# A fused two-layer decoder with routed experts: fixed first expert blocks, routing by pairs of tiles, and small VectorE work moved or joined

### What does this kernel compute?

```
x += attn0(ln(x))        # ternary weights, int8 activations, rms norm and rotation of q and k, 16 heads on 4 kv heads, causal
x += xattn0(ctx, ln(x))  # cross attention with 16 heads and a key mask
x += moe(ln(x))          # 8 experts 128 -> 512 -> 128, silu gate, top 2 per token
x += attn1(ln(x))        # linear causal attention (cumulated k v), scaled by exp(-n)
x += match(ln(x), ctx)   # the context row with the largest cosine similarity
x += ffn1(ln(x))         # 128 -> 512 -> 128, fixed point, piecewise linear GELU
```

### What was edited?

1. **Fixed first blocks.** In each group the first 8 of the 15 units are one for each expert: unit j < 8 holds rows 0 to 127 of expert j's region and loads expert j's weights. W and X of these units take constant addresses and no longer wait for the table; X still waits for the scatters. The table covers the other 7 units, counting the tiles of each expert beyond its first. `spread` has five steps more. The "sp" list has W:0 and W:1 ahead of the mask rows, W:2 and W:3 behind them.
2. **Routing by pairs.** `route`, `rank` and `slots` run for two tiles, four times in all; a rank also counts the earlier tiles of the group. A scatter waits for its own pair's slots.
3. **Epsilons on GpSimd.** `moments` ends with bn_aggr; `deviation` adds the epsilon on GpSimd, waits for it and takes the power. So in all 24 jobs and the pair stages; in the match GpSimd also forms D times the variance.
4. **Output scales on GpSimd.** `osc` multiplies ygam by two masks with the weights' alpha and adds the two columns; `update` waits for it. `yq` waits for the scale four jobs earlier.
5. **Joined maxima.** `shift` takes one maximum over 1024 columns.
6. **Rotation ahead of its scale.** `rotC` multiplies by cosine and sine and adds before the rms power is known; `rotB` then only scales, two instructions.
7. **Order.** All five lists are written anew. The clearing of textv and vn goes behind rstd:2. The tensor list has 96 fillers instead of 88. In the new vector list:

The core of the diff (a line of "..." marks what is left out):

```diff
-        scat:4 scat:5 scat:6 scat:7 rstd:14 rstd:15 bias:12 bias:13 bias:14 bias:15 h:0 h:1 prstd:2 h:2 h:3 h:4 h:5 h:6 h:7
+        scat:0 scat:1 scat:2 scat:3 scat:4 scat:5 osc:9 scat:6 rstd:13 scat:7 osc:10 osc:11 rstd:14 bias:12 bias:13 rstd:15
+        h:0 bias:14 h:1 h:2 bias:15 h:3 h:4 h:5 prstd:2 h:6 h:7 h:8 h:9 h:10 h:11 scat:8 scat:9 h:12 h:13 h:14 prstd:3 h:15
+        h:16 h:17 scat:10 scat:11 h:18 h:19 h:20 h:21 scat:12 scat:13 scat:14 scat:15 h:22 h:23 h:24 h:25 h:26 h:27 h:28 h:29
...
-        krows:0 W:0 W:1 X:0 X:1 X:2 W:2 W:3 X:3 X:4 X:5 W:4 W:5 W:6 X:6 X:7 X:8 X:9 Y:0 Y:1 Y:2 Y:3 W:7 Y:4 Y:5 W:8 W:9 X:10
-        X:11 X:12 X:13 W:10 W:11 W:12 X:14 W:13 Y:6 Y:7 W:14 W:15 Y:8 Y:9 Y:10 Y:11 X:15 Y:12 W:16 X:16 X:17 Y:13 Y:14 W:17
-        X:18 X:19 W:18 W:19 X:20 X:21 X:22 X:23 W:20 W:21 X:24 X:25 Y:15 W:22 Y:16 W:23 W:24 Y:17 Y:18 X:26 Y:19 W:25 W:26
+        W:0 W:1 krows:0 W:2 W:3 X:0 X:1 X:2 X:3 X:4 X:5 W:4 W:5 X:6 Y:0 X:7 X:8 Y:1 Y:2 W:6 X:9 W:7 W:8 W:9 X:10 Y:3 Y:4 X:11
+        X:12 X:13 W:10 X:14 Y:5 Y:6 Y:7 W:11 W:12 W:13 W:14 Y:8 Y:9 Y:10 Y:11 W:15 X:15 X:16 W:16 X:17 Y:12 Y:13 Y:14 X:18
+        W:17 X:19 X:20 W:18 W:19 W:20 X:21 X:22 X:23 X:24 W:21 W:22 Y:15 Y:16 Y:17 W:23 W:24 Y:18 Y:19 Y:20 X:25 X:26 W:25
...
             def weights_in(u):
                 g, j = UNIT[u]
-                sp.wait_ge(C["tab_ready"], g + 1)
                 if u >= WB:
                     sp.wait_ge(C["down_mm"], u - WB + 1)
-                row = sp.value_load(tab[g][0:1, 0, j:j + 1], min_val=0, max_val=(E - 1) * P)
+                if j < E:
+                    sp.dma_start(wbuf[:, u % WB, :], d["w"][j * P:j * P + P, :]).then_inc(w_loaded[u % WB], 16)
+                    return
+                sp.wait_ge(C["tab_ready"], g + 1)
+                row = sp.value_load(tab[g][0:1, 0, j - E:j - E + 1], min_val=0, max_val=(E - 1) * P)
                 sp.dma_start(wbuf[:, u % WB, :], d["w"][bass.ds(row, P), :]).then_inc(w_loaded[u % WB], 16)
 
             def rows_in(u):
                 g, j = UNIT[u]
-                sp.wait_ge(C["tab_ready"], g + 1)
                 sp.wait_ge(scattered[g], 16 * 2 * SIZE[g])
                 if u >= WB:
                     sp.wait_ge(C["xgT_mm"], u - WB + 1)
-                row = sp.value_load(tab[g][0:1, 1, j:j + 1], min_val=0, max_val=E * REGION - P)
+                if j < E:
+                    sp.dma_start(xg[:, u % WB, :], d["xg"][g][j * REGION:j * REGION + P, :]).then_inc(xg_loaded[u % WB], 16)
+                    return
+                sp.wait_ge(C["tab_ready"], g + 1)
+                row = sp.value_load(tab[g][0:1, 1, j - E:j - E + 1], min_val=0, max_val=E * REGION - P)
...
+            steps = [0]
+
+            def settle(ins):
+
+                steps[0] += 1
+                ins.then_inc(pool_step, 1)
+                pool.wait_ge(pool_step, steps[0])
+
+            def deviation(tt):
+
+                settle(nc.gpsimd.tensor_scalar(powed[:, 0, tt], mv[:, tt, 1], LN_EPS, None, ALU.add))
+                return power(rstd[:, tt], powed[:, 0, tt], minus_half)
...
-                pool.wait_ge(C["slot_ready"], g + 1)
+                pool.wait_ge(C["slot_ready"], t // 2 + 1)
...
+            def out_scale(n):
+                b = n % DEEP
+                pool.wait_ge(S["y_scaled"], nth(n, "A") + 1)
+                pool.wait_ge(tabs_ready, 1)
+                if n >= DEEP:
+                    pool.wait_ge(S["x_updated"], n - DEEP + 1)
+                settle(nc.gpsimd.tensor_tensor(oscale[:, b, :], ygam[:, b, :], own[:, :], ALU.mult))
+                nc.gpsimd.tensor_tensor(oscale[:, b, 0:1], oscale[:, b, 0:1], oscale[:, b, 1:2], ALU.add).then_inc(S["out_scale"], 1)
...
+                nc.gpsimd.tensor_scalar(powed[:, 1, tt], mv[:, tt, 1], float(D), None, ALU.mult)
+                deviation(tt)
...
+            def rank(q):
+
+                g = GROUP[2 * q]
+                t = 2 * q - FIRST[g]
+                fill("Mp", (C["rank_took"], q + 1))
+                pe.wait_ge(C["hot_ready"], q + 1)
                 pe.wait_ge(tabs_ready, 1)
-                n = SIZE[g] * E
-                mm(Mp[:, 0:n], before_b[:, :], hot_b[g][:, :], start=True, stop=False, skip_group_check=True)
-                for s_ in range(1, SIZE[g]):
-                    mm(Mp[:, s_ * E:n], ones_b[:, :], hot_b[g][:, 0:n - s_ * E], start=False, stop=s_ == SIZE[g] - 1,
+
+                def chosen_in(i):
+                    return hot_b[g][:, i * E:i * E + E]
+
+                mm(Mp[:, 0:2 * E], before_b[:, :], hot_b[g][:, t * E:t * E + 2 * E], start=True, stop=False, skip_group_check=True)
+                for i in range(t):
+                    mm(Mp[:, 0:2 * E], ones_b[:, :], chosen_in(i).unsqueeze(1).to_broadcast([P, 2, E]), start=False, stop=False,
                        skip_group_check=True)
-                for t in range(SIZE[g]):
-                    ins = mm(Mp[:, n:n + E], ones_b[:, :], hot_b[g][:, t * E:t * E + E], start=t == 0, stop=t == SIZE[g] - 1,
-                             skip_group_check=True)
+                ins = mm(Mp[:, E:2 * E], ones_b[:, :], chosen_in(t), start=False, stop=True, skip_group_check=True)
+                if q == LAST[g]:
+                    for i in range(SIZE[g]):
+                        ins = mm(Mp[:, 2 * E:3 * E], ones_b[:, :], chosen_in(i), start=i == 0, stop=i == SIZE[g] - 1,
+                                 skip_group_check=True)
                 ins.then_inc(C["rank_mm"], 1)
...
-                link(ins)
-                tt = slice(tiles[0], tiles[-1] + 1)
-                return v.tensor_scalar(powed[:, 0, tt], mv[:, tt, 1], LN_EPS, None, ALU.add)
+                return ins
...
+                link(v.tensor_tensor(own[:, 0:1], before_tok[:, 64:65], alphas[:, 3:4], ALU.mult))
+                link(v.tensor_tensor(own[:, 1:2], alphas[:, 3:4], own[:, 0:1], ALU.subtract))
...
+                v.tensor_tensor(m1[:, :, :], qk, cgain[:, :, :], ALU.mult)
+                swapped = qkv[:, b, :].rearrange("p (s u c) -> p s u c", u=2, c=HD // 2)[:, :, ::-1, :]
+                link(v.tensor_tensor(rot[:, b, :, :].rearrange("p s (u c) -> p s u c", u=2), swapped,
+                                     sgain[:, :, :].rearrange("p s (u c) -> p s u c", u=2), ALU.mult))
+                v.tensor_tensor(rot[:, b, :, :], rot[:, b, :, :], m1[:, :, :], ALU.add).then_inc(S["turned"], 1)
...
+            def rotate_c(n):
...
+                r = rms[:, b, 1, :]
+                v.tensor_tensor(qkpad[:, b, 0:16, 0:HD], rot[:, b, 0:16, :], r[:, 0:16].unsqueeze(2).to_broadcast([P, 16, HD]), ALU.mult)
...
-                for r in range(2):
-                    at = mpad[:, i % 2, :, AUG].rearrange("p (c r e) -> p c r e", c=2, r=2)
-                    ins = v.tensor_reduce(at[:, :, r, :], sc[:, 8 * r:8 * r + 8, :].rearrange("p (c e) k -> p c e k", c=2), X, ALU.max)
+                at = mpad[:, i % 2, :, AUG].rearrange("p (c r e) -> p r c e", c=2, r=2)
+                ins = v.tensor_reduce(at, sc.rearrange("p (r c e) k -> p r c e k", r=2, c=2), X, ALU.max)
...
-                    for a in range(2):
-                        o = slice(64 * a, 64 * a + 64)
-                        ins = v.tensor_tensor(small[o, 3:4], ygam[o, b, a:a + 1], alphas[o, 3:4], ALU.mult)
-                    link(ins)
-                    v.scalar_tensor_tensor(x[:, t, :], AC[:, 0:D], small[:, 3:4], x[:, t, :], ALU.mult, ALU.add)\
+                    dve.wait_ge(S["out_scale"], nth(n, "A") + 1)
+                    v.scalar_tensor_tensor(x[:, t, :], AC[:, 0:D], oscale[:, b, 0:1], x[:, t, :], ALU.mult, ALU.add)\
                         .then_inc(S["x_updated"], 1)
...
+            def route(q):
+
+                g = GROUP[2 * q]
+                tt = slice(2 * q - FIRST[g], 2 * q - FIRST[g] + 2)
+                dve.wait_ge(C["lg_in"], q + 1)
                 if g:
+                    dve.wait_ge(C["rank_mm"], FIRST[g] // 2)
+                top(g, 0, tt)
+                link(v.scalar_tensor_tensor(base[g][:, 1, tt, :], hot[g][:, 0, tt, :], -3.0e38, base[g][:, 0, tt, :], ALU.mult, ALU.add))
+                top(g, 1, tt)
+                v.tensor_tensor(hot_b[g][:, tt.start * E:tt.stop * E].rearrange("p (t e) -> p t e", e=E), hot[g][:, 0, tt, :],
+                                hot[g][:, 1, tt, :], ALU.add).then_inc(C["hot_ready"], 1)
+
+            def slots(q):
+
+                g = GROUP[2 * q]
+                tt = slice(2 * q - FIRST[g], 2 * q - FIRST[g] + 2)
+                dve.wait_ge(C["rank_mm"], q + 1)
+                ins = v.tensor_tensor(place[g][:, tt, :], Mp[:, 0:2 * E].rearrange("p (t e) -> p t e", e=E),
+                                      ebase.unsqueeze(1).to_broadcast([P, 2, E]), ALU.add)
+                if q == LAST[g]:
+                    link(ins)
+                    ins = v.tensor_scalar(tiles_of[:, :], Mp[:, 2 * E:3 * E], 1.0, 1.0 / P, ALU.max, ALU.mult)
+                ins.then_inc(C["rank_took"], 1)
```

(22 more changed lines are left out.)

278 lines of the change are left out of this document (128 added, 150 removed).

### What did one profiled run look like?

How to read it: one execution, slowest core, us unless ns; L and a number is a source line. 1 busy time by engine, 2 the same in 40 slices (tenths; PEclk the granted TensorE clock), 3 DMA queues, 4 the chain that set the end, 5 groups by cost and what they waited for, 6 DMA issues and landing times.

```text
span 350.3 us, 11308 instructions
## 1 busy us (share of the span) xinstructions
PE 288.3 (82%) x4176; PEld 225.1 (64%) x4176; DVE 236.8 (68%) x796; ACT 187.0 (53%) x531; POOL 143.8 (41%) x179
## 2 busy tenths in 40 slices
PE   1858999999998879999895879999986487997464
PEld 1324676667666569999784868999975256864243
DVE  3887688988868765426835137734676999676784
ACT  1599834457432416455442347774538297634571
POOL 8199041326403725235684377513551832012000
PEclk9978999999999989999999899999999579999768
DMA  8940000000000537647884686446630100000001
GB/s 266 402 184 1 10 5 3 2 4 5 3 2 12 174 113 248 222 145 255 263 249 124 220 276 200 157 153 205 209 123 16 38 24 17 18 6 0 0 0 32
DMA packets 19767, 38.41 MB, mean 110 GB/s; under 512 B 2152, under 2 KB 13032, under 8 KB 19584
## 3 DMA queue, kind: packets, MB, share of 16 engines
q1 hardware_dynamic: 17504, 34.59, 29.8%
q0 software_dynamic: 1024, 2.10, 2.0%
q10 hardware_dynamic: 1184, 1.00, 0.9%
HBM read 29.88 MB, written 7.73 MB: 107 GB/s over the span
## 4 chain that ended last, share of the span: by engine, by line
PE 54%; DVE 12%; issue 11%; DMA 9%; ACT 9%; POOL 4%; POOLq 0%; SPq 0%; ACTq 0%; DVEq 0%
PE FU L555 11%; PE OA L564 5%; PE OA L741 5%; PE FU L682 4%; PE Sp L667 3%; DMA xg<-xall,slot 3%; DMA keyT<-yg,home 3%; ACT keyT L981 2%; PE Sp L682 2%; DMA text<-in_ctx 2%; PE OA L770 2%; PE Mp L858 2%; POOL xg L482 2%; PE OA L781 1%; PE Mp L710 1%
## 5 line engine op out<-in xcount | busy, mean ns | idle before, releaser
L555 PE MATMUL FU<-xgT,wbuf 128*128 128x128 f32 x480 | 65.1, 284 | 4.5 <-DVE hh L1446 3.2
L460 POOL TENSOR_TENSOR hh<-hh,uu 128x256 f32<-128x256 f32 x60 | 43.1, 733 | 59.3 <-DVE hh L1446 59.0
L555 PEld LDWEIGHTS FU<-xgT,wbuf 128*128 128x128 f32 x480 | 59.6, 197 | 6.5 <-DMA wbuf<-in_w 3.7
L454 POOL TENSOR_TENSOR rstd<-powed,minus_half 128x1 f32<-128x1 f32 (+1 forms) x36 | 22.0, 612 | 75.5 <-DVE powed L1122 61.9
L1446 DVE SCALAR_TENSOR_TENSOR hh<-th,FU 128x256 f32<-128x256 f32 x60 | 24.7, 420 | 41.3 <-ACT uu L886 40.9
L454 POOL TENSOR_TENSOR rms<-rms,minus_half 128x20 f32<-128x20 f32 x8 | 29.2, 3649 | 24.3 <-DVE rms L1216 24.3
L896 ACT ACTIVATE th<-FU 128x256 f32<-128x256 f32 x60 | 23.2, 387 | 23.8 <-PE FU L555 23.3
L564 PE MATMUL OA<-wbuf,hh 128*128 128x128 f32 x240 | 33.6, 284 | 1.8 <-ACT ys L886 1.3
L564 PEld LDWEIGHTS OA<-wbuf,hh 128*128 128x128 f32 x240 | 30.1, 197 | 3.1 <-ACT ys L886 1.5
L886 ACT ACTIVATE uu<-FU 128x256 f32<-128x256 f32 x60 | 23.3, 389 | 0.0
L973 ACT ACTIVATE keys<-Qp,params,consts 128x128 f32<-128x128 f32 x64 | 23.2, 483 | 0.0
(11 more groups left out here) (264 smaller groups left out, 678.1 us busy)
## 6 DMA issues: line engine op xcount, KB each, us to landing
wbuf<-in_w SPq DMA_DIRECT2D x30, 768.0 KB, 4.6
xg<-zeros SPq DMA_DIRECT2D x2, 2048.0 KB, 15.7
xg<-xg SPq DMA_DIRECT2D x30, 64.0 KB, 3.1
yg<-ys SPq DMA_DIRECT2D x30, 64.0 KB, 2.9
params<-in_params SPq DMA_DIRECT2D x1, 1503.5 KB, 10.2
x<-in_x ACTq DMA_DIRECT2D x1, 512.0 KB, 4.6
text<-in_ctx SPq DMA_DIRECT2D x1, 512.0 KB, 7.1
out<-x SPq DMA_DIRECT2D x4, 128.0 KB, 1.8
```

Of the source, the lines that this page charges most:

```text
L454: return nc.gpsimd.tensor_tensor(o, base, exponent[:, 0:o.shape[1]], ALU.pow)
L460: nc.gpsimd.tensor_tensor(hh[:, u % NB, :], hh[:, u % NB, :], uu[:, u % NB, :], ALU.mult)\
L555: ins = mm(FU[:, v % 2, 256 * part + P * i:256 * part + P * i + P], wbuf[:, u % WB, c:c + P], xgT[:, u % 2, :], start=True, stop=True)
```

### How long did it take before?

| | |
|---|---|
| median of 3 runs | 354.57 us (353.76 to 356.07) |
| the profiled execution | 352.06 us, span 350.3 us |
| busy in the span | PE 288.3, PEld 225.1, DVE 236.8, ACT 187.0, POOL 143.8 us |
| instructions | PE 4176, DVE 796, ACT 531, POOL 179 |
| DMA | 38.41 MB, 30 weight loads of 768 KB |

### What was predicted before the run?

TensorE was taken as the bound, with slack only at the experts' entry and the passage between groups. Terms -3 - 6 - 0.5 + 1 + 0 = -8.5 us gave 346 us from the median, own range 341 to 350, 8-in-10 range 337 to 353.5.

### Did it help?

Run time went down by 3.8%.

The changed kernel takes 340.82 us (median of 4 runs, 340.05 to 343.7), the kernel before 355.32 us on the same chip (353.76 to 361.6): a ratio of 0.962 with a 95% interval of 0.954 to 0.970. A second series gave 340.88 us and 0.965 (0.955 to 0.976). Single runs of the kernel before lie between 346.4 and 361.6 us over the four series, so each ratio here, those of the experiments to the kernel before too, is formed from the faster, undisturbed runs of both kernels alone. The profiled execution took 341.06 us, span 339.3, against a span of 350.3 before: 11.0 us less. The sum of the prediction for such an execution was -8.5. So of the 5.2 us between 346 and 340.8 only 2.5 lie in what the two profiles show.

A forecast was written before the change was run, and what follows sets the result against it.

The forecast's parts named there:

- all of it comes through: Rival: both starts earlier with the faster landing and the slack gained whole, -15.2 us, 339.4 us; chance 0.21.
- Both stretches named: TensorE's slack: entry into the experts, 100 to 130 (10.8 us), and passage from group 0 to 1, 170 to 200.
- The signs named: First gate_up at 123 to 125, group 0's last scatter near 115, TensorE over 8 us busy per 10 from 170 to 200.
- Routing by pairs, group 0: Entry into the experts: four scatters left instead of eight, gate_up 0 earlier by 4.8 us, 3 reaching the end.
- Early weights: First eight blocks' weights without the table: gain 0 by itself, up to 2.7 us if the last scatter lands faster.
- Routing by pairs, group 1: Passage to group 1: last scatter about 4.0 us earlier, gain 6 us, bounds 4.0 and 8.7.
- The reason given for W:15: Passage to group 1: W:15 stands ahead of X:15, so the weights are no longer stuck behind the rows.
- VectorE's relief: Work taken off VectorE, mostly in attention jobs up to 110, counted as -0.5 us (0 to -3).
- my net of -4.4: VectorE's work: small steps removed against routing steps added, net -4.4 us, its sum falling from 236.8 to about 232.
- The added routing steps: VectorE: 8.2 us of routing steps added, 5 of them between gates, counted as +1 us (0 to +3).
- GpSimd's small add: Epsilon steps on GpSimd: 0.15 us plus 0.07 of wait, as on VectorE, so 0 on each chain.
- The slower rival: In-order queues meet the new waits; if rstd:13 comes at 120 or later, +6 us, 360 us; chance 0.08.

The follow-up runs named there:

- after_again: The changed kernel unaltered, profiled a second time as the yardstick of the experiments: 340.88 us.
- scat7_first: Changed kernel with the last scatter of group 0 (scat:7) issued ahead of rstd:13 on GpSimd: 341.64 us in one run.
- late_scat0: Changed kernel with group 0's eight scatters waiting for the slots of both pairs: 348.08 us.
- late_weights2: Changed kernel with the fixed blocks' weights waiting for the table again, W:0 and W:1 ahead of X:0, W:2 and W:3 behind X:2: 344.81 us.
- thin_fill: Changed kernel without the 17 filler matmuls between rank:1 and xgT:0 in TensorE's list: 346.35 us.
- late_scat1: Changed kernel with group 1's eight scatters issued in one block after the slots of all four tiles: 345.42 us.
- w15_early: Changed kernel with W:15 ahead of the stores Y:8 to Y:11 in SyncE's list: 342.48 us.
- eps_back: Changed kernel with the epsilon additions and the product D times variance back on VectorE: 341.26 us.
- small_back: Changed kernel with epsilons, D times variance, output scales and the two half maxima back on VectorE: 343.01 us.
- late_weights: Changed kernel with the fixed blocks' weights waiting for the table again, W:0 to W:3 behind the mask rows and ahead of X:0: 349.52 us.
- maxima_back: Changed kernel with the row maximum split into two halves again: 341.18 us.

### Why was the prediction right, point by point?

**The number.** 340.8 is inside the range for 8 in 10, but just outside the forecast's own 341 to 350, and 1.4 us from the rival "all of it comes through" (339.4) against 5.2 from the forecast. Both gains that were forecast are in the traces, but the size is nearer to the rival's. That the wider range held it is owed to the rival being in that range, and in part to luck: 2.7 of the 5.2 us come from how far the median of the kernel before lay above its profile.

**Where the gain could lie: right.** Both stretches named were the ones that gained, and TensorE's own work stayed. The signs named were there: gate_up 0 at 123.4, the last scatter of group 0 at 114.56, 9.65, 8.12 and 8.49 us busy from 170 to 200, scatters of 3.9 us behind slots:3, and a tail of 82.3 us.

**Routing by pairs, group 0: mechanism right, size under the measured.** scat:7 was foreseen at 114.5, with rstd:13 due at the same time; the trace has 114.56 and 113.79. From there I gave 4.8 us to the start of gate_up 0 and 3 to the end. The trace has 5.2 and 3.9. The term is 0.9 too small in size by this profile and 2.2 by after_again's, so the allowance for attention work that moves behind the start was right only to that. But its reason was incomplete: I wrote that the rows alone hold the entry, and counted only the scatters' shift. The rows came 8.65 us earlier and TensorE did not follow; tile 13's attention work took the rows' place as the bound, which scat7_first shows.

**Early weights: the step that failed.** I set them at 0 by themselves, on the ground that TensorE did not wait for weights before. Taking them back cost 8.6 us with four loads ahead of X:0 and 3.9 in the order of the kernel before, with two. What they free is the row load: 9.32 and 6.55 us behind weights in the two chains above, against the page's median of 1.9 us for a row load in the kernel after. The upper bound that I had for this part, 2.7 us if the last scatter lands faster, was of the right kind: X:0 did follow its scatter by 2.45 us instead of 5.68, 3.2 us less. Some 2.5 of them are the landing (2.42 us in after_again instead of 4.90). The other 0.7 are the address read that the fixed blocks save, for which the prediction had no term. I had also all four loads behind the clearing of xg; two of them stood beside it, and the norms of the routing came no later for it (pair 0 at 92.52 instead of 93.85). The Trainium skill (DMA: Bandwidth & Descriptors, "Anatomy of one DMA — SWDGE (gpsimd) path") has a fixed part of about 2.0 us for a DMA, most of it the receipt of the write. The 2.42 us of after_again agree with it; the 4.90 beside the weights are more than twice that, and the runs do not separate the load on HBM from that on the queues.

These parts aren't a sum. late_scat0 (7.2), late_weights2 (3.9) and thin_fill (5.5) each undo one thing at the entry, and together they are far more than the 3.9 to 5.2 us that the entry gave: each of them alone opens a gap, and the gap costs the clock as well.

**The clock: not in the sum.** For the entry I had no term for the clock at all, though the earlier trace rows show 0.87 in 120 to 130. In the passage I had it, as 1.7 us. thin_fill shows what is at stake there, 4.2 us at gate 0 with the scatters in time; what the change itself won back of it is 1.7 us at most, by the rows above. That may be what the entry's term was short by; no run shows it.

**Routing by pairs, group 1: right.** I took -6 of a possible 4.0 to 8.7 us; the gates give -6.5. The last scatter came 7.9 us earlier, 4.0 more than the gates before it, as foreseen. late_scat1 takes 4.5 us of the median back, and 5.8 of the gates. The reason given for W:15 was wrong: it stood ahead of X:15 in the kernel before too. It isn't the weights ahead of X:15 that help but the stores ahead of W:15 (w15_early).

**VectorE's relief: -0.5 was too small.** Undoing it costs about 2 us (343.01 against 340.9) and 3 at gate 0, at the edge of the bounds of 0 to -3. I had argued that TensorE has no gap over 1 us in that stretch; yet the epsilons reach the routing's start. In the trace the norm of pair 1 is not earlier than before (99.4 against 97.53), since the new order puts other work ahead of it; without the relief it is at 102.3. VectorE's sum fell to 234.2 us instead of my 232. The join of the maxima gave more than I allowed, 2 x 687 - 1222 = 152 ns each and 2.4 us in all, against my 1.6 at most, so the rest of my net of -4.4 fell short by some 2.6 us.

**The added routing steps: +1 was too much.** From gate 34 to gate 59 the kernel lost 0.4 us; with the two larger entries it isn't to be seen alone.

**GpSimd's small add: right within its bounds.** I took 0.15 us; it is 0.226 for the epsilon, and 0.21 and 0.20 for the two steps of the output scale, against 0.154 on VectorE. In the tail, where I had four such steps on the chain, the time fell by 1.1 us all the same. The Trainium skill (GPSIMD Engine Reference, "Performance versus the Vector engine") speaks for VectorE: there GpSimd takes 1.96 times its time, for 2048 columns. Here, at one column, the ratio is 226 / 154 = 1.47. The moves together pay all the same, since they leave a busy VectorE queue ahead of the routing: eps_back and small_back put it later. That the epsilons alone pay in time is not shown.

**The rivals.** "All of it comes through" (339.4) had 0.21 and was the nearer number. Its terms were the landing and the whole of the slack. The landing did come; of the slack the passage gave 6.5 of its 8.7. The slower rival needed rstd:13 at 120 or later; it came at 113.79. late_scat0 goes part of that way: rstd:13 at 117.36, and 7.2 us lost.

What stays open: how the 3.9 to 5.2 us of the entry divide between scatters, weights and clock, since each was only undone in the presence of the others; the 1.1 us of the tail, and the 2.7 us by which the medians moved beyond the profiles; and what the rotation ahead of its scale and the new order of the five lists do by themselves, which was not tried.

### What carries over to other kernels?

A load that "nobody waits for" can still be what makes the next small load late: look at which queue it shares, and at the landing of the small one, before it is costed at nothing. Where two waits stand in a row (scatters, then stores behind a blocked load in an in-order queue), mending the second alone can show nothing, so try both together. And where TensorE is about to enter its busiest stage, cost a gap ahead of it twice: once as time, and once as the slow clock behind it.

### What the hardware did that I had not expected

- Taking 17 unused matmuls out made the kernel 5.5 us slower (346.35 against 340.88); the granted clock fell from 1.00 to 0.55 and 0.59 over twenty microseconds. In late_weights, where the clock fell behind a wait, gate_up's eight matmuls took 1.71 us instead of 0.90.
- A 64 KB load took 9.32 us behind four of 768 KB and 6.55 behind two, with a median of 1.9 in the changed kernel.
- Reading one address from a table on SyncE put about 0.75 us between a wait that had ended and the load that needed it, at the entry and at the passage of the kernel before.
- X:0 was issued 2.38 to 2.45 us after the start of scat:7 in both profiles of the changed kernel, late_scat0, late_scat1, thin_fill, small_back, eps_back, maxima_back and w15_early, and 2.25 in scat7_first, whatever else differed. The landing view of the first profile gives 2.8 us as the shortest, but it has no landing for any of group 0's eight scatters. That of after_again has them, and scat:7 lands 2.42 us after its issue there:

```profile
DMA to landing us min/median/max: 2.2/2.6/5.9
```
